# Filling TensorE's waits in the head of a graph-network kernel with 24 zero products instead of 19 identity transposes

### What does this kernel compute?

```python
def ref(X, A, Wv, bv, aw, ab, Wk, bk):          # X (16,512,256), A (16,512,512), Wk (3,256,256)
    d = Wv.shape[1]
    Xw = X @ Wv + bv
    sj = Xw @ aw[:d, 0]
    si = Xw @ aw[d:, 0]
    e = jax.nn.leaky_relu(sj[:, None, :] + si[:, :, None] + ab[0], negative_slope=0.2)
    alpha_matrix = A * jnp.exp(e)
    transition = alpha_matrix / (jnp.sum(alpha_matrix, axis=-1, keepdims=True) + 1e-12)
    H = jnp.zeros(X.shape[:-1] + (d,), dtype=X.dtype)
    Xk = X
    for k in range(Wk.shape[0]):
        H = H + Xk @ Wk[k] + bk[k]
        Xk = jnp.einsum('bij,bjd->bid', transition, Xk)
    return jax.nn.relu(H)
x = _layernorm(x + ref(x, adj, ...), axis=-1)
```

### What was edited?

The first group of 12 transposes of the identity becomes 8 products of a 128x128 block of zeros with a 128x512 tile of zeros in fp32r, and the group of 7 becomes 16 such products. The zeros are a new SBUF tile, set by VectorE as its first instruction; the first group waits for that tile, and the wait for the identity moves behind it. Everything else stays, except that the change also removes 20 blank lines at the file's head, which shifts line numbers.

```diff
-WARM_UPS_X = 12
-WARM_UPS_W = 7
+WARM_UPS_X = 8
+WARM_UPS_W = 16
...
         ident = sb("ident", [P, P])
+        warm = sb("warm", [P, N], F32R)
...
+        warm_made = sem("warm_made")
...
-            def warm_up(transposes):
-                for _ in range(transposes):
-                    pe.transpose(adj_ps[:, 0, 0:P], ident[:, :], ident[:, :])
+            def warm_up(products):
+                for _ in range(products):
+                    pe.matmul(adj_ps[:, 0, :], warm[:, 0:P], warm[:, :], start=True, stop=True)
...
+            pe.wait_ge(warm_made, 1)
+            warm_up(WARM_UPS_X)
             pe.wait_ge(ident_made, 1)
-            warm_up(WARM_UPS_X)
             turn_x(FIRST, 0)
             turn_x(FIRST, 1)
             sum_bias()
...
+            dve.memset(warm[:, :].bitcast(F32), 0.0).then_inc(warm_made, 1)
             dve.memset(ones[:, :], 1.0).then_inc(bias_ones_made, 1)
```

### What did one profiled run look like?

One profiled execution on the slowest core, in us unless ns is written; L12 is line 12 of the kernel. 1 busy time (PEld: TensorE's weight loads), 2 busy tenths in 40 slices (PEclk: granted clock), 3 DMA queues, 4 the chain that ended last, 5 costly groups with the idle time before them and its releaser, 6 DMA issues.

```text
span 391.4 us, 7974 instructions
## 1 busy us (share of the span) xinstructions
PE 377.2 (96%) x2773; PEld 354.1 (90%) x2773; DVE 298.7 (76%) x763; ACT 217.8 (56%) x451; POOL 157.9 (40%) x203
## 2 busy tenths in 40 slices
PE   5799999999999999999999999999999999999993
PEld 4679899999989999998999999899999989999893
DVE  0767787877778778777887877788787778878785
ACT  2264817647384664738467373746737375673832
POOL 2314434445342454534245353424535352453512
PEclk9589999999999999999999999999999999999999
DMA  7604050512406051140604114060411506001013
GB/s 222 247 2 162 2 161 3 180 36 74 144 2 214 0 167 47 64 150 0 214 0 157 57 42 172 0 214 0 148 66 30 184 0 214 0 0 56 1 55 107
DMA packets 26846, 35.18 MB, mean 90 GB/s; under 512 B 1069, under 2 KB 18480, under 8 KB 26832
## 3 DMA queue, kind: packets, MB, share of 16 engines
q1 hardware_dynamic: 26192, 34.34, 25.9%
q10 hardware_dynamic: 560, 0.52, 0.6%
q0 software_dynamic: 80, 0.13, 0.2%
HBM read 26.61 MB, written 8.39 MB: 89 GB/s over the span
## 4 chain that ended last, share of the span: by engine, by line
PE 93%; DVE 4%; DMA 2%; ACT 0%; issue 0%; POOLq 0%; SPq 0%; DVEq 0%; POOL 0%
PE feat_ps L289 12%; PE feat_ps L291 12%; PE feat_ps L290 12%; PE hop_ps L333 8%; PE hop_ps L335 8%; PE hop_ps L334 8%; PE hop_ps L350 7%; PE hop_ps L354 7%; PE hop_ps L351 7%; PE adj_ps L317 7%; PE xt_ps L278 3%; DMA wv_sb<-in_L_gnn_Wv_dram 2%; PE xt_ps L308 2%; DVE scratch L722 1%; DVE dots L740 1%; DVE xt_low L554 0%
## 5 line engine op out<-in xcount | busy, mean ns | idle before, releaser
L791 POOL TENSOR_TENSOR alpha_low<-alpha,alpha_high 128x512 fp32r<-128x512 f32 x63 | 82.2, 1317 | 82.8 <-ACT alpha_high L457 82.8
L289 PE MATMUL feat_ps<-w_high,xt_high 128*128 128x260 f32 (+1 forms) x256 | 92.7, 362 | 3.0 <-DVE w_low L731 1.9
L291 PE MATMUL feat_ps<-w_high,xt_low 128*128 128x260 f32 (+1 forms) x256 | 88.0, 344 | 0.0
L290 PE MATMUL feat_ps<-w_low,xt_high 128*128 128x260 f32 (+1 forms) x256 | 87.8, 343 | 0.0
L463 ACT CAST g_high<-g 128x256 fp32r<-128x256 f32 x64 | 25.9, 405 | 93.5 <-DVE g L603 92.1
L333 PE MATMUL hop_ps<-g_high,alpha_high 128*128 128x258 f32 x256 | 73.9, 289 | 0.0
L335 PE MATMUL hop_ps<-g_high,alpha_low 128*128 128x258 f32 x256 | 72.6, 284 | 0.0
L334 PE MATMUL hop_ps<-g_low,alpha_high 128*128 128x256 f32 x256 | 72.0, 281 | 0.0
L350 PE MATMUL hop_ps<-g_high,alpha_high 128*128 128x256 f32 x248 | 70.5, 284 | 0.0
L354 PE MATMUL hop_ps<-g_low,alpha_high 128*128 128x256 f32 x248 | 69.1, 279 | 0.0
L351 PE MATMUL hop_ps<-g_high,alpha_low 128*128 128x256 f32 x248 | 69.0, 278 | 0.0
(11 more groups left out here) (78 smaller groups left out, 686.9 us busy)
## 6 DMA issues: line engine op xcount, KB each, us to landing
a_in<-in_adj_dram SPq DMA_DIRECT2D x16, 1024.0 KB, 5.3
x_in<-in_x_dram SPq DMA_DIRECT2D x16, 512.0 KB, 3.6
out_dram<-y SPq DMA_DIRECT2D x15, 512.0 KB, 3.1
w_raw<-in_L_gnn_Wk_dram SPq DMA_DIRECT2D x2, 256.0 KB, 8.1
aw_row<-in_L_gnn_aw_dram ACTq DMA_DIRECT2D x1, 256.0 KB, 5.2
w_raw<-in_L_gnn_Wk_dram ACTq DMA_DIRECT2D x1, 256.0 KB, 6.9
wv_sb<-in_L_gnn_Wv_dram SPq DMA_DIRECT2D x1, 256.0 KB, 8.0
out_dram<-y SPq DMA_DIRECT2D x1, 256.0 KB, 2.2
```

What stands on the lines that cost most here:

```text
L289: pe.matmul(ps, xh, w_high[:, dt, c0:c1], start=(dt == 0), stop=False)
L290: pe.matmul(ps, xh, w_low[:, dt, c0:c1], start=False, stop=False)
L291: mm = pe.matmul(ps, xl, w_high[:, dt, c0:c1], start=False, stop=(dt == DT - 1))
L791: pool.tensor_tensor(alpha_low[:, n.slot, j, :], alpha[:, j, :], alpha_high[:, n.slot, j, :].bitcast(F32), ALU.subtract).then_inc(alpha_sp ...
```

### How fast was the old version?

| what | value |
|---|---|
| median of 3 runs | 392.16 us (391.44 to 392.19) |
| the three runs | 392.16, 392.19, 391.44 us |
| span of the profiled execution | 391.4 us |
| mean granted TensorE clock over the span | 0.981 |
| TensorE matmul busy | 377.2 us (96%) |
| VectorE busy | 298.7 us (76%) |
| ScalarE busy | 217.8 us (56%) |
| GpSimd busy | 157.9 us (40%) |
| TensorE's share of the chain that ended last | 93% |

### What was predicted before the run?

TensorE work was taken to fill almost everything after the head, so only the first 22 us could change. VectorE's earlier last copy (1.2 to 1.4 us), shorter transposes and 0.2 us summed to 1.9 to 2.0 us: 390.2 us, range 389.4 to 391.3.

### Did it help?

Run time stayed within half a per cent, up by 0.32%.

| | before | after |
|---|---|---|
| median | 390.81 us (14 runs, 389.22 to 392.19) | 392.39 us (14 runs, 391.77 to 393.27) |
| ratio after / before | | 1.0032, 95% interval [1.0017, 1.0048] |
| profiled execution, span | 391.4 us | 390.5 us (its own time 392.29 us) |

The change makes the kernel slower, by 1.6 us between the medians, whose own quotient of 1.0040 lies inside the interval. Two things have to be seen before the traces are compared. More runs of the kernel before moved its median from 392.16 us (3 runs) to 390.81 us (14 runs). And in every run whose span is listed, the time is about 1.8 us above the span (392.29 against 390.5). The profiled execution of before, with a span of 391.4 us, therefore stands for about 393.2 us, above all 14 of its timed runs. The profiled execution of after, at 392.29 us, is near its median. Read alone, the two spans have the wrong sign.

What follows compares the result with a forecast made beforehand.

Steps and rivals of the forecast that it cites:

- The base of the sum: Head: TensorE's clock at 0.50 from just after 8 us to near 21.7 us, as in the trace of before.
- The gain itself: After the first feature tiles: VectorE's last copy 1.2 to 1.4 us sooner, transposes 1.09 to 0.60 us, next product 0.2 us.
- It overruns the 13.32 us start, but costs nothing: Products behind x end near 14 to 15.5 us; free if two feature tiles are done about when VectorE comes at 16.56 us.
- Three terms: Products behind x: start at 9.64 us, clock rising between 13.5 and 16.5 us, first two feature tiles done about 16.56 us.
- The other side: Clock low through all 16 products, ending at 16.5 us; real products at half clock 3 us late, about 394.5 us.
- The chance given to slower: Whole kernel: slower was given 0.05, against faster 0.86 and same 0.09.
- carried to the end in full: After the head: the chain of TensorE work carries the head's gain of about 1.9 to 2.0 us to the end.
- The expectation that the products would bring the clock back earlier: Head, during the 16 products: clock rises between 13.5 and 16.5 us, instead of near 21.7 us.

### Why was the prediction wrong?

**The main cause of the outcome.** The 16 products behind x, the tile that TensorE transposes first, overran the wait that they were to fill. They stand in TensorE's queue before the first feature products, and in the trace after the change these started at 16.44 us instead of 13.32 us. With the 16 products behind x alone, and the old 12 transposes in front, the kernel took 392.43 us; with 8 instead of 16 of them it took 390.63 us, as the kernel before beside it (390.64 us); with 24 it took 394.3 us. With the 8 products in front alone the ratio to before was 1.0004 [0.9989, 1.0019], so they cost nothing measurable.

**The base of the sum: the first step that failed.** The prediction took the trace of before, with the clock at 1.2 GHz until 21.7 us, for what every run does, and subtracted from a median of 392.16 us what a full clock would save in it, 1.9 to 2.0 us. That trace had a span of 391.4 us. Since time is 1.8 us above span, it stands for about 393.2 us, so the base was 1.0 us too low even for that execution. And of 29 later runs of before, 19 had spans of 388.7 to 389.1 us, 2.3 us or more below the profiled one. With 8 products behind x, 9 of 12 spans were 388.7 to 388.9 us, no shorter than these. So in the usual executions the products won nothing.

**The gain itself was sized well, for the execution that it was read from.** From VectorE's first bias addition to the four transposes behind the last one it took 4.06 us before (16.56 to 20.62 us) and 2.81 us after (17.46 to 20.27 us), and from there to the end 370.8 against 370.2 us. Together that is about 1.85 us. In the slower executions the gain is visible: with 8 products behind x none of 12 spans reached 390.0 us, where 10 of 29 did before. That shortens the tail of the distribution, as far as 12 runs can show it, and leaves the median where it was.

**"It overruns the 13.32 us start, but costs nothing": the second step that failed.** The limit was put in the right place, at VectorE's first bias addition near 16.6 us, but the products were to end near 14 to 15.5 us. The feature products behind them started only at 16.44 us in the trace of after and at 16.78 us with the old front. Three terms were too small.

- The start was 10.95 us and 10.46 us, not 9.64 us. In the trace of after the bias product ahead waited for its rows until 9.84 us; with the old front the transposes of x took 1.94 us, against 1.22 us in the trace of before.
- The clock came back only at about 14.6 us, so that 8 or 9 of the 16 products ran at some 0.43 us each, (14.6 - 10.95) / 0.43. With the old front about 13 of the 16 did.
- VectorE can begin only 1.0 us after the first feature product starts (16.44 to 17.46 us, 16.78 to 17.79 us), even at full clock.

So the products had to end by about 15.6 us, 1.0 us before VectorE is ready; the prediction allowed itself no margin for a start that depends on a transfer. What this cost in one execution is plainest with the old front: the bias was ready at 16.68 us and VectorE waited 1.11 us for the features. With 24 products it waited 1.82 us. In the trace of after it waited only 0.26 us, since a late transfer had held the bias itself back to 17.20 us.

**The sum put right.** The traced execution of before stands for 393.2 us. Less the gain of 1.85 us, plus the 0.90 us by which VectorE's first addition came later (17.46 against 16.56 us), that gives 392.25 us; the traced execution of after took 392.29 us. This explains these two executions. The loss between the medians is another difference, 1.76 us between 16 and 8 products, and is shown by the number of products, not by these rows.

**The other side was named.** A time of 394.5 us was given for a clock low through all 16 products and at half clock behind them. That did not happen in any trace: the clock rose during the products, and the features behind them ran at full clock. But the loss came by the way named there, the features starting 3 us late. The chance given to slower, 0.05, was too small, since a loss needed much less than that case.

**What held.** From the start of the four transposes behind the last bias addition to the end it is 370.2 us in each trace in which the clock was up by then (20.27 us of 390.5, 19.52 of 389.7, 20.92 of 391.1): the delay in the head is carried to the end in full, as was said. The expectation that the products would bring the clock back earlier agrees with the traces. In the three with seven transposes behind x it came back between 20.9 and 21.9 us, and in the five with 8 to 24 products between 13 and 16 us, judged by the spacing of the products (0.43 us, then 0.23 us).

**The clock from run to run.** Each of these traces is one execution. The lower group of spans of the unchanged kernel has runs listed at 0.989. As an estimate, (1 - 0.989) x 388.8 / 0.5 is 8.6 us of recorded half clock in the whole run, while the profiled execution, listed at 0.981, had 13.6 us of it in the head alone (8.1 to 21.7 us). So the clock seems to rise earlier in some runs of the unchanged kernel too; no trace of such a run shows it. The Trainium skill, "TensorE: Matmul & The Clock Gate", section "What's actually happening", says that the moment at which the clock rises varies from run to run of one kernel; the two listed values agree with that.

**Still open.** What a run of the unchanged kernel at 388.7 us does in the head is not known, since every profiled execution of before and of the kernel with 8 products was among the slowest of its set (391.0 of 388.7 to 391.0 us, 389.7 of 388.7 to 389.7 us). The traces account for 1.1 us of the 1.80 us between 16 products with the old front and 8 products; in which wait the rest lies is not shown. For the same reason the 0.56 us that 12 products cost over 8 has no row behind it. One candidate was not tested. In all eight profiled executions an operation of VectorE on one column, in the chain that makes the bias, took 2.21 to 2.23 us beside a GpSimd subtraction, while the next ones of the chain took 0.15 to 0.16 us. If it came ahead of the subtraction in the shorter executions, VectorE would be ready up to 2 us earlier (an estimate from these rows), and 16 products would hold it up for longer than the traces show.

### What carries over to other kernels?

Filler work in an in-order queue has to end early enough for the engine that needs the real work behind it, at the slowest clock and with the latest start that a transfer ahead of it allows; here 8 products of 512 columns behind x did this and 16 cost 1.8 us. Before a profile is used as the base of a sum, its span has to be set beside the spans or times of other runs: here the profiled execution was 2.6 us slower than the usual one, and the forecast gain was read from its low clock, which no usual run is shown to have had for as long. A change that acts on the clock's start-up should be judged on the spread of the runs as well as on the median.

### What did the hardware show that was not expected?

In these traces the granted clock in the windows reads 1.00 until the first change that the trace records, whatever the durations of the work say. With 12 products behind x all windows up to 22 us read 1.00, while the 8 products in front took 3.78 us (0.47 us each, against 0.24 us later) and the 8 transposes of x took 1.94 us against 1.03 us for the same ones at full clock:

```profile
1.47 3.78 PE L349 MATMUL adj_ps<-warm 128*128 128x512 f32 x8 [1.47 <-DVE warm L695]
7.00 1.94 PE L260 MATMUL xt_ps<-ident,x_in 128*128 128x128 f32 x8 [1.75 <-DMA x_in<-in_x_dram]
```

The mean granted clock of a run can mislead for the same reason: after the change, runs listed at 0.997 took 392.81 to 393.27 us and those at 0.986 to 0.988 took 392.25 to 392.64 us. In the head the durations of known products are the better measure of the clock.

One VectorE operation on a single column took 2.23 us in the chain that makes the bias, where the next one took 0.16 us. It ended together with a GpSimd subtraction that had started just before it (14.12 + 2.68 = 16.80 us, 14.59 + 2.23 = 16.82 us), and it sets when VectorE is ready for the first features:

```profile
14.12 2.68 POOL L825 TENSOR_TENSOR w_low<-w_raw,w_high 128x1024 fp32r<-128x1024 f32 x1 [3.85 <-ACT w_high L503]
...
14.59 2.23 DVE L722 TENSOR_TENSOR dots<-dots 128x1 f32<-128x1 f32 x1
...
16.85 0.16 DVE L725 TENSOR_TENSOR bias_row<-dots,ab_col 128x1 f32<-128x1 f32 x1
```

The Trainium skill, "SBUF — State Buffer", section "SBUF: two separate sides", says that a VectorE operation with two SBUF inputs and a GpSimd operation that reads SBUF exclude each other for a whole instruction. The two rows agree with that.
